# A gated graph layer and a normalised hop in one pass: new buffers for the prologue, and a rearranged exchange between ranges

### What is the reference?

```python
def layernorm(x): return (x - mean(x)) / sqrt(var(x) + 1e-5)

# layer 0
messages   = x @ W_msg + b_msg
q, k       = messages @ W_q, messages @ W_k
gates      = sigmoid(q @ k.T / sqrt(128) + gate_bias) * adj * adj
aggregated = gates @ messages
updated    = relu(concat([x, aggregated], 1) @ W_upd + b_upd)
x1         = layernorm(x + layernorm(updated) * ln_gamma + ln_beta)
# layer 1
a_hat = adj + eye
d     = rsqrt(sum(a_hat, -1))
h     = (a_hat * d[:, None] * d[None, :]) @ x1
out   = layernorm(x1 + relu(h @ W + b))
```

### Which lines change?

- The prologue's pieces lie in `sT`, the store of the sums, and no longer in two chunk buffers. All four chunk buffers take part from the start, their loads shared between the SyncE and ScalarE queues; `load_x(c)` comes at a fixed earlier step, 8 steps apart, in place of behind the stores of column c-1.
- `load_cols`, the exchange's load of transposed rows and of `x`, stands 20 steps ahead of the exchange in place of at it, and for column c waits for that column's store only.
- ScalarE copies the exchanged rows from PSUM to `rows_sb` at once (`rows_out`); moments and the first normalisation read SBUF. `y` goes back through PSUM in two halves of one bank each.
- The inverse roots of the degrees are made in the same Newton chain as those of the first normalisation (16 columns wide).
- Hops of the last column are not split; they read `y` from `y_rows` directly, in float32.
- `KEPT_BACK` goes from 12 to 8 chunks, `HOP_START` from 24 to 30, the exchange of the last range has steps of its own (`LAST`), and the finish's steps lie closer.

Renamed semaphores, their lists and the calls in the step loops are left out here.

```diff
--- before.py
+++ after.py
@@ -28,17 +28,18 @@
 SPLIT = 2
 SQR = 4
 LEAD = 3
-HOP_START = 24
-KEPT_BACK = 12
+HOP_START = 30
+KEPT_BACK = 8
 SPLIT_V = (1, 3)
 NAT = 4
-EARLY = 2 * NC
-
-MID = dict(evac0=-3, deg=0, evac1=1, deg_rd=1, cols=0, dinv=2, upd=3, relu=4, beta=4, rows=5, stat1=6, inv1=6,
-           norm1a=8, norm1b=9, gamma=9, affine=10, stat2=12, inv2=12, norm2a=14, norm2b=15, ya=16, yb=17, x1=16,
-           yhi=18, ylo=18, keep=19, yt=20, yadd=21)
+
+MID = dict(cols=-20, beta=-16, evac0=-3, deg=0, evac1=1, deg_rd=1, upd=3, relu=4, rows=5, rows_rd=6, stat1=7, inv1=8,
+           norm1a=12, norm1b=13, gamma=14, affine=16, stat2=18, inv2=18, norm2a=21, norm2b=22, ya=23, yb=24, x1=24,
+           yhi=25, ylo=25, keep=27, yt0=26, yadd0=27, yt1=28, yadd1=29)
+LAST = dict(MID, relu=3, rows=4, rows_rd=4, stat1=5, inv1=5, norm1a=7, norm1b=7, gamma=8, affine=9, stat2=10, inv2=10,
+            norm2a=12, norm2b=12, ya=13, yb=13, x1=13, yt0=15, yadd0=15, yt1=15, yadd1=16)
 HALVES = (range(KT // 2), range(KT // 2, KT))
-FIN = dict(res=-4, z=1, scale=2, bias=3, stat=4, inv=4, norm=5, out=6)
+FIN = dict(res=-4, z=1, scale=2, bias=2, stat=3, inv=3, norm=5, out=5)
 PRO = dict(xt=0, xt_rd=1, mt=1, mt_rd=2, m=2, m_rd=3, qhi=3, qlo=4, k=4, khi=5, klo=5, keep=6)
 
 
...
@@ -107,7 +108,7 @@
 
     def add_chunk(self, block, col):
         n = len(self.chunks)
-        buf = n % 2 if n < EARLY else n % NAT
+        buf = n % NAT
         older = [m for m, ch in enumerate(self.chunks) if ch.buf == buf]
         if older:
             assert self.tiles[self.chunks[older[-1]].last].v == V - 1
...
@@ -118,7 +119,7 @@
         t.hop = len(self.hops)
         if t.v == 0:
             self.visits.append(Visit(t.block, t.col, bank, t.hop, fused=not t.hop_only))
-        if t.v in SPLIT_V:
+        if t.v in SPLIT_V and t.col < NC - 1:
             t.split = len(self.splits)
             self.splits.append(t)
         self.hops.append(t)
...
@@ -211,15 +212,12 @@
         vec_all = sb("vec_all", [P, 3, D])
         bm_col, bu_col, gb_col, eps_col = (sb(n, [P, 1]) for n in ("bm_col", "bu_col", "gb_col", "eps_col"))
         dinv = sb("dinv", [P, NC * KT])
-        degs, root, sd, rstd, nmr = (sb(n, [P, KT]) for n in ("degs", "root", "sd", "rstd", "nmr"))
-        guess = sb("guess", [P, KT], I32)
+        root, sd, rs = (sb(n, [P, 2 * KT]) for n in ("root", "sd", "rs"))
+        nmr = sb("nmr", [P, KT])
         stats = sb("stats", [P, KT, 6])
         mv = sb("mv", [P, KT, 2])
 
-        def part(whole, i):
-            return whole[:, 4 * i:4 * i + 4, :].rearrange("p a b -> p (a b)")
-
-        in_h = [part(nat[2 + n // 4], n % 4) for n in range(8)]
+        in_h = [sT[:, n * CW:(n + 1) * CW] for n in range(8)]
         p_x, p_xT, p_mT = in_h[0:2], in_h[2:4], in_h[4]
         p_qhi, p_qlo = in_h[5].bitcast(F32R), in_h[6].bitcast(F32R)
         w_msg, w_q, w_k, w_qT, w_kT, w_g = (in_h[7][:, n * D:(n + 1) * D] for n in range(6))
...
@@ -291,8 +289,10 @@
                               src.rearrange("(c s) w -> s c w", s=BLK)).then_inc(nat_in[ch.buf], DMA)
 
         def at_mid(name, step):
+            if step == NC * RANGE + LAST[name]:
+                return NC - 1
             c, off = divmod(step - MID[name], RANGE)
-            return c - 1 if off == 0 and 1 <= c <= NC else None
+            return c - 1 if off == 0 and 1 <= c < NC else None
 
         def at_fin(name, step):
             c, off = divmod(step - FIN[name] - plan.last_col - 3, 4)
...
@@ -310,6 +310,9 @@
 
         def mid_ps(c):
             return lg[0] if c == NC - 1 else hop_ps
+
+        def yt(c, part):
+            return lg[1][:, bank(part)] if c == NC - 1 else hop_ps[:, bank(1)]
 
         fused_loads = [(rg, c) for rg in range(NC) for c in range(rg - 1)]
 
...
@@ -352,9 +355,7 @@
                              ).then_inc(yf_in[f % 2], DMA)
 
             def load_cols(c):
-                if c == 0:
-                    sp.wait_ge(xT_kept[0], DMA * NC // 2)
-                    sp.wait_ge(xT_kept[1], DMA * NC // 2)
+                sp.wait_ge(xT_kept[c % 2], DMA * (c // 2 + 1))
                 sp.wait_ge(x1_kept, DMA * c)
                 sp.wait_ge(y_rd, 2 * c)
                 sp.dma_start(rows_sb[:, :], xT_dram[:, col_at(c)]).then_inc(cols_in, DMA)
...
@@ -365,7 +366,7 @@
             def load_res(c):
                 if c == 0:
                     sp.wait_ge(x1_kept, DMA * NC)
-                    sp.wait_ge(ylo_rd, NC)
+                    sp.wait_ge(agg_done, GATES)
                 sp.wait_ge(zr_rd, max(0, c - 1))
                 sp.dma_start(f_res[c % 2], x1_dram[c]).then_inc(res_in[c % 2], DMA)
 
...
@@ -386,28 +387,22 @@
             for n, src in enumerate((ln_gamma, ln_beta, b1)):
                 sp.dma_start(vec_rows[:, n * D:(n + 1) * D], src.rearrange("(a d) -> a d", a=1)
                              ).then_inc(const_in, DMA)
-            load_chunk(sp, 0, (0, 2, 1, 3))
+            load_chunk(sp, 0, (0, 1))
             load_x(1)
-            load_chunk(sp, 1, (0, 2, 1, 3))
+            for n in range(1, NAT):
+                load_chunk(sp, n, (0, 1))
             for step in range(STEPS):
                 rg, at = divmod(step, RANGE)
                 for t in plan.tiles_of[step]:
                     if t.v == V - 1 and (n := plan.chunks[t.chunk].then) >= 0:
                         sp.wait_ge(turned, t.n + 1)
                         load_chunk(sp, n, (0, 1))
-                if step == RANGE - 1:
-                    sp.wait_ge(klo_rd, NC)
-                    sp.wait_ge(q_kept, DMA * 2 * (NC - 1))
-                    for p in range(2):
-                        sp.wait_ge(xT_kept[p], DMA * NC // 2)
-                    load_chunk(sp, EARLY + 2, (0, 2, 1, 3))
-                    load_chunk(sp, EARLY + 3, (0, 2, 1, 3))
                 if step == 1:
                     keep_chunk(0)
                 if (c := at_pro("keep", step - V)) is not None:
                     keep_chunk(c)
-                    if c + 1 < NC:
-                        load_x(c + 1)
+                if step % (2 * V) == 2 and 2 <= (c := step // (2 * V) + 2) < NC:
+                    load_x(c)
                 for f, (r, c) in enumerate(fused_loads):
                     if step == r * RANGE + V * (2 * (NC - r + c) - 2) + 5:
                         load_y(f)
...
@@ -486,41 +481,41 @@
                 op.then_inc(chain, 1)
                 pool.wait_ge(chain, links[0])
 
-            def rsqrt(dst, src, plus):
-                link(nc.gpsimd.tensor_scalar(root[:, :], src, plus, None, ALU.add))
-                link(nc.gpsimd.tensor_scalar(dst.bitcast(I32), root[:, :].bitcast(I32), -0.5, float(0x5F3759DF),
+            def newton(w):
+                y, work, x_ = rs[:, 0:w], sd[:, 0:w], root[:, 0:w]
+                link(nc.gpsimd.tensor_scalar(y.bitcast(I32), x_.bitcast(I32), -0.5, float(0x5F3759DF),
                                              ALU.mult, ALU.add))
                 for n in range(3):
-                    link(nc.gpsimd.tensor_tensor(sd[:, :], dst, dst, ALU.mult))
-                    link(nc.gpsimd.tensor_tensor(sd[:, :], sd[:, :], root[:, :], ALU.mult))
-                    link(nc.gpsimd.tensor_scalar(sd[:, :], sd[:, :], -0.5, 1.5, ALU.mult, ALU.add))
-                    link(nc.gpsimd.tensor_tensor(dst, dst, sd[:, :], ALU.mult))
-
-            def inverse():
-                rsqrt(rstd[:, :], mv[:, :, 1], EPS)
-                link(nc.gpsimd.tensor_scalar(sd[:, :], mv[:, :, 0], -1.0, None, ALU.mult))
-                return nc.gpsimd.tensor_tensor(nmr[:, :], sd[:, :], rstd[:, :], ALU.mult)
-
-            def invert_degrees(c):
-                pool.wait_ge(deg_rd, c + 1)
-                rsqrt(dinv[:, c * KT:(c + 1) * KT], degs[:, :], 1.0)
+                    link(nc.gpsimd.tensor_tensor(work, y, y, ALU.mult))
+                    link(nc.gpsimd.tensor_tensor(work, work, x_, ALU.mult))
+                    link(nc.gpsimd.tensor_scalar(work, work, -0.5, 1.5, ALU.mult, ALU.add))
+                    link(nc.gpsimd.tensor_tensor(y, y, work, ALU.mult))
+
+            def inverse(w, also=None):
+                link(nc.gpsimd.tensor_scalar(root[:, 0:KT], mv[:, :, 1], EPS, None, ALU.add))
+                newton(w)
+                if also is not None:
+                    link(nc.gpsimd.tensor_copy(also, rs[:, KT:2 * KT]))
+                link(nc.gpsimd.tensor_scalar(sd[:, 0:KT], mv[:, :, 0], -1.0, None, ALU.mult))
+                return nc.gpsimd.tensor_tensor(nmr[:, :], sd[:, 0:KT], rs[:, 0:KT], ALU.mult)
 
             def invert1(c):
                 pool.wait_ge(var1, c + 1)
+                pool.wait_ge(deg_rd, c + 1)
                 pool.wait_ge(x1_rd, 2 * c)
-                inverse().then_inc(inv1, 1)
+                inverse(2 * KT, dinv[:, c * KT:(c + 1) * KT]).then_inc(inv1, 1)
 
             def invert2(c):
                 pool.wait_ge(var2, c + 1)
                 pool.wait_ge(n_rd, 2 * (c + 1))
```

(102 more changed lines are left out.)

### What does the profiler show before the change?

One profiled execution on the slowest core, in us unless ns is written; L12 is line 12 of the kernel. 1 busy time (PEld: TensorE's weight loads), 2 busy tenths in 40 slices (PEclk: granted clock), 3 DMA queues, 4 the chain that ended last, 5 costly groups with the idle time before them and its releaser, 6 DMA issues. The chain is left out here.

```text
span 2840.9 us, 26367 instructions
## 1 busy us (share of the span) xinstructions
PE 2583.4 (91%) x8326; PEld 1562.2 (55%) x8326; DVE 1728.2 (61%) x1873; ACT 1464.2 (52%) x1668; POOL 2094.6 (74%) x1817
## 2 busy tenths in 40 slices
PE   6877779889999999999999999989999999888874
PEld 3544446555556565656665666655666556554543
DVE  4555657646766775676656666565566544546774
ACT  4544556546655655565546544564454645433333
POOL 5555668658887987798868877787787877657665
PEclk9988989989999999999999999999999999999997
DMA  8667989878899898989789998996888967668981
GB/s 233 195 165 211 256 188 229 204 178 200 234 226 221 210 260 197 218 210 251 198 214 211 236 228 203 226 213 182 224 209 227 205 165 175 137 144 239 290 227 40
DMA packets 494688, 588.29 MB, mean 207 GB/s; under 512 B 18387, under 2 KB 453334, under 8 KB 494550
## 3 DMA queue, kind: packets, MB, share of 16 engines
q10 hardware_dynamic: 237248, 310.68, 43.0%
q1 hardware_dynamic: 257302, 275.95, 39.7%
HBM read 548.54 MB, written 38.01 MB: 206 GB/s over the span
## 5 line engine op out<-in xcount | busy, mean ns | idle before, releaser
L955 DVE TENSOR_TENSOR sq<-lg,sq 128x1024 f32<-128x1024 f32 x512 | 624.0, 1219 | 837.6 <-ACT lg L629 837.2
L800 PE MATMUL lg<-q_sb,k_sb 128*128 128x512 f32 x3072 | 1005.5, 463 | 69.2 <-DVE sq L955 66.1
L948 DVE STREAM_TRANSPOSE adjT<-nat 128x1024 f32<-128x1024 f32 x800 | 959.6, 1224 | 103.7 <-DMA nat<-in_adj 103.4
L815 PE MATMUL acc<-sq,m_sb 128*128 128x512 f32 x2048 | 981.8, 602 | 0.0
L629 ACT ACTIVATE lg<-lg,gb_col 128x1024 f32<-128x1024 f32 x512 | 556.2, 1086 | 810.7 <-PE lg L800 787.8
L456 POOL TENSOR_TENSOR adj_lo<-adjT,adj_hi 128x1024 fp32r<-128x1024 f32 x256 | 606.3, 2376 | 311.3 <-ACT adj_hi L636 311.0
L800 PEld LDWEIGHTS lg<-q_sb,k_sb 128*128 128x128 f32 x3072 | 585.6, 191 | 417.4 <-issue 223.8
L450 POOL TENSOR_TENSOR degp<-degp,adjT 128x512 f32<-128x512 f32 x496 | 637.0, 1284 | 94.9 <-DVE adjT L948 53.8
L452 POOL TENSOR_TENSOR degp<-degp,adjT 128x512 f32<-128x512 f32 x496 | 636.1, 1282 | 38.9
L815 PEld LDWEIGHTS acc<-sq,m_sb 128*128 128x128 f32 x2048 | 393.4, 193 | 353.0 <-issue 319.6
L625 ACT ACTIVATE sq<-adjT 128x1024 f32<-128x1024 f32 x512 | 538.4, 1052 | 88.7 <-DVE adjT L948 75.8
(11 more groups left out here) (95 smaller groups left out, 717.2 us busy)
## 6 DMA issues: line engine op xcount, KB each, us to landing
nat<-in_adj SPq DMA_DIRECT2D x408, 512.0 KB, 7.1
nat<-in_adj ACTq DMA_DIRECT2D x392, 512.0 KB, 9.4
k_sb<-k_split ACTq DMA_DIRECT2D x56, 1024.0 KB, 9.2
m_sb<-messages ACTq DMA_DIRECT2D x56, 512.0 KB, 11.0
y_s<-y_split SPq DMA_DIRECT2D x21, 512.0 KB, 14.7
k_split<-k_sb SPq DMA_DIRECT2D x8, 1024.0 KB, 8.8
q_split<-nat SPq DMA_DIRECT2D x14, 512.0 KB, 10.3
q_sb<-q_split ACTq DMA_DIRECT2D x14, 512.0 KB, 14.6
```

The source lines that it names most:

```text
L800: last = nc.tensor.matmul(lg[g % 2][:, bank(slot)], k_sb[j % 2][:, kp, tile_at(2 * t.v + slot)], q_sb[:, qp, bank(h)], start=(kp == 0 and ...
L815: last = nc.tensor.matmul(acc[:, bank(h)], m_sb[j % 2][:, tile_at(2 * t.v + slot)], sq[g % SQR][:, bank(slot)], start=(at in (0, V) and sl ...
L948: nc.vector.transpose(adjT[t.n % RING][:, :].rearrange("p (k c s) -> p k c s", k=2, s=BLK), nat[ch.buf][:, :, 2 * t.v * BLK:(2 * t.v + 2) ...
L955: nc.vector.tensor_tensor(sq[g % SQR][:, :], lg[g % 2][:, :], sq[g % SQR][:, :], ALU.mult).then_inc(gated, 1)
```

### What were the times without the change?

| | |
|---|---|
| time, median of 3 runs | 2842.59 us (2838.69 to 2843.53) |
| the profiled execution | 2842.74 us, span 2840.9 us |
| busy: TensorE / GpSimd / VectorE / ScalarE | 91% / 74% / 61% / 52% |
| mean granted TensorE clock | 0.957 |
| data moved | 588.29 MB, mean 207 GB/s |
| VectorE turns of `adjT` (L948) | 800, mean 1224 ns |
| GpSimd `adj_lo` (L456) | 256, mean 2376 ns |

### Did it help?

Run time went down by 6.4%.

The changed kernel takes 2659.95 us (median of 4 runs, 2658.31 to 2664.95) against 2842.7 us: ratio 0.936, 95% interval 0.935 to 0.938. The profiled execution spans 2659.4 us.

A forecast was written before the change was run, and what follows sets the result against it. Savings were expected where TensorE is not full: prologue 40, first exchange 20, later exchanges 5, unsplit tail columns 41, moved hops 5, together 111 us off, so 2732 us, range 2690 to 2780.

The forecast's parts named there:

- Prologue: Range 0: asking for x earlier hides most of TensorE's 46.1 us of waits for its loads; 40 us off.
- First exchange: Exchange after range 0: transposed rows asked 20 steps earlier are there in time, ending a 22.1 us wait; 20 us off.
- Ranges 1 and 7: Range 1 gains the first exchange's 20 us; range 7 pays 25 us of TensorE time for sixteen hops from the tail.
- the copy out of PSUM: Later exchanges, TensorE nearly full: this copy and the joint chain give perhaps 5 us in all.
- Tail: After range 7: unsplit columns take 41 us off, and sixteen hops moved out save 30 us of loads.
- the unsplit columns: Tail: without the split on GpSimd and ScalarE a column takes 16.5 us, not 22.35; 41 us off over seven.
- The sixteen hops moved to range 7: From the tail: cost TensorE 25 us in range 7, save the tail 30 us of loads; 5 us off.
- Exchanges 2 to 6: Exchanges after the first, TensorE nearly full: copy out of PSUM and joint chain give perhaps 5 us.
- The rival of the prediction: Seven exchanges: denser hops and 1.1 us copies stall ScalarE and VectorE some 20 us each; about 2870 us; slower: chance 0.03.

### Why the forecast had the direction and missed the size

Some words first: the work is cut into eight ranges, 0 to 7, with an exchange between each two that turns sums into rows, and a tail at the end. Range 0 holds the prologue. The matrix comes in chunks of 2 MB through four buffers; a tile (a quarter of a chunk) is gated, or multiplied with the normalised rows `y`, which is a hop, or both. A split hop takes a high and a low part of its tile, the low one made by GpSimd.

The main cause of the 183 us is that loads which came too late in the kernel before now come in time, so that TensorE neither stands still for them nor works at 1.2 GHz in place of 2.4 GHz after the gaps; the unsplit last column is the second. Three kinds of wait behind DMA loads were undone or put back by themselves, and they account for about half of the gain: loads of x 54 us, rows behind 4 MB of chunks 19 us, and 18 us for the later start of each range's hops (step 30 of 64 in place of 24), which shortened the waits for chunks whose buffer came free too late. Keeping back fewer chunks brings another 18 us, in part by the same waits. Splitting the last column again costs 29 us. These were tried partly in the kernel before and partly in the changed one, so they need not add up exactly.

The step of the forecast that failed is the wait that it left out in ranges 1 and 7: it took them as full apart from one wait for the exchanged rows, and put VectorE's waits for matrix chunks at nothing. The four long ones were 70.4 us in these two ranges. TensorE's waits behind VectorE, 66.1 us over the whole kernel and 35.7 us of them in these two ranges, made the largest sum among its waits, larger than the two that the forecast counted (46.1 us for x and 22.1 us for the rows). Ranges 1 and 7 together became 55 us shorter, where the forecast had them 5 us longer; that is 60 of the 71 us by which the sum was short.

**Prologue: forecast -40 us, measured -46 us; right in cause, and close partly by luck.** The prediction took TensorE's 46.1 us of waits for x and held back 6 us, for other waits that would show in their place. With the x loads alone put back behind the stores, range 0 rose from 283.6 to 336.5 us and the kernel from 2660 to 2714 us. So in the changed kernel the early request alone brings 53 us of range 0, more than the waits of 44.8 us that it removes, because the clock came with it. The mean granted clock of range 0 is 0.99 with early loads and 0.91 with late ones, and TensorE's busy time for the same work 254.0 and 266.4 us. The rows around one of these waits show it: 0.67 in the 10 us with the wait and 0.81 in the next, in which TensorE was busy throughout. In the longest gap of the kernel before, 22 us at the first exchange, the clock granted from 350 to 360 us was 0.50, the level of 1.2 GHz. The Trainium skill (page "TensorE: Matmul & The Clock Gate", section "HAM oscillation — how this bites in real kernels") describes such a cycle, a wait for a load between pieces of work and each next piece started cold; here the six gaps, none over 10 us, and the two clocks agree with it. The change gives 7 us back at the very start: TensorE waits 15.5 us in place of 8.2 us for the small vectors. That 8 MB of chunks are now asked beside them, in place of 4 MB, is a likely reason, which no run tests. The forecast had neither the clock nor this wait, and the two nearly cancel.

**First exchange: forecast -20 us for asking the rows 20 steps earlier; the gain came, the reason was wrong.** With the load put back to the exchange in the changed kernel, only 3.1 us were lost and TensorE did not wait. What had made the rows late was the queue: the kernel before asked at the end of range 0 for two whole chunks, eight loads of 512 KB, directly ahead of the rows, and the issues then took up to 7.0 us each on SyncE (4.71 us for the rows, and 0.40 us with no such loads ahead of them). With only the rows put ahead of these eight loads, the kernel before lost its 22.1 us wait and 18.6 us of time: the rows were issued 32.6 us earlier, and landed after 12.3 in place of 18.1 us. In the changed kernel those loads don't exist at that place, since all four buffers are in use from the start. By the Trainium skill (page "DMA: Bandwidth & Descriptors", section "Queues, rings and completion order") each DMA engine consumes a queue's descriptors in ring order, and the shorter landing agrees; the larger part of the delay, the 32.6 us, passed on SyncE before the issue. The prediction had read the waiting line of the trace rightly and had not looked at what the same queue was sending in the 30 us before.

**Ranges 1 and 7: forecast -20 and +25 us, measured -43.5 and -11.5 us; a whole mechanism was missing.** In the kernel before VectorE waited four times, 15.7 to 18.5 us each, for a matrix chunk: twice in range 1 and twice in range 7, though the DMA was busy for 0.74 of range 7 only. The buffers are taken in strict turn, and in these two ranges a chunk with hops alone (four of its tiles over 16 steps) is consumed so slowly that its successor is asked for one tile before it is needed. The whole time of that load lies open, and it was a long one: the loads asked on ScalarE's queue at the first of the two waits in range 7 landed after 11.6 to 16.9 us, as eight loads of 512 KB were asked within 9 us and the DMA was full for some 20 us (share 1.09). With the eight hops of range 1 placed in its last eight steps, and nothing else altered, the two waits left in the changed kernel (21 us) vanished and it became 17.2 us faster, at a higher DMA share (1.05 against 0.96). The later start of the hops alone, in the kernel before, shortened range 1 by 13.7 and range 7 by 12.9 us. With the 17.1 us that the rows ahead of the burst gave in range 1, this leaves 12.7 of its 43.5 us without an experiment of their own. Keeping back 8 chunks in place of 12 gives range 7 six hop chunks and not two, so none lingers: the 25 us of TensorE work that the prediction added there did arrive (24.6 us of busy time), but the range grew by only 17.9 us, as gaps closed beside them.

Range 7 lost another 16.5 us (29.4 with twelve chunks kept back in both kernels, less the 12.9 that the hops' start explains). No run tests these by themselves, but the traces of the two kernels with twelve chunks kept back and the hops from step 30, the kernel before and the changed one, show where most of them went. In the kernel before, with the hops from step 30, TensorE stands still twice ahead of a hop, with no releaser named (total us, times, longest; then the pieces in order of time):

```profile
PE hop_ps L840 <- issue: 9.7, 2, 5.6
...
2231.65 1.52 ACT L651 ACTIVATE rows_sb<-hop_ps,nmr,rstd 128x128 f32<-128x128 f32 x4
2233.28 2.05 PE L840 MATMUL hop_ps<-adjT,y_f 128*128 128x512 f32 x2 [5.62 <-issue]
...
2296.03 1.18 DVE L1013 TENSOR_TENSOR sT<-hop_ps,sT 128x1024 f32<-128x1024 f32 x1
2297.46 2.05 PE L840 MATMUL hop_ps<-adjT,y_f 128*128 128x512 f32 x2 [4.08 <-issue]
```

Both times the hop begins 0.1 to 0.3 us after ScalarE or VectorE has finished with the exchange's values in `hop_ps`, the PSUM space that the hops also write, and the kernel's text has TensorE wait for just that. In the changed kernel, which copies the rows out of PSUM at once and sends `y` back in halves, range 7 has neither wait. TensorE's busy time there is also 6 us less (302.3 us against 308.3 us), at a clock of 1.00 in place of 0.97. So the copy out of PSUM, priced by the forecast as part of 5 us in all, is the likely source of some 10 us here, and the clock of some 6 us.

**Tail: forecast -71 us, measured -70.0 us; the cause is right, the match is partly luck.** Each column took 21.8 us on the mean (the forecast read one turn, 22.35 us), and takes 16.5 us now, as forecast. With the split alone put back, the distance rose to 20.8 us and the tail from 233.3 to 261.9 us, so 4.3 of the 5.3 us a column hung on the split. The split is thus worth 28.6 us, where the forecast gave the unsplit columns 41 us. The sixteen hops moved to range 7 took 32.4 us off the tail (30 forecast). The sum came out by some 9 us (303.3 - 32.4 - 28.6 - 233.3) that the forecast had no term for; the closer steps of the finish and of the last exchange may bring them, which no run tests.

**Exchanges 2 to 6: forecast -5 us, measured -10.2 us**, 5 us in each of ranges 2, 3 and 4, none in 5, and 5.4 us lost in range 6. No run tests where the gain of ranges 2 to 4 comes from. The rival of the prediction, stalls of some 20 us at each exchange from denser hops, is real but small: with the later start of the hops alone, range 6 of the kernel before became longer by 12.2 us and range 3 by 4.8 us, in an execution 6 us slower than the median. In range 6 both that kernel and the changed one show 7.3 us in two waits of hops for VectorE's sums, which the kernel before does not have.

### What carries over to other kernels?

When buffers are taken in strict turn, look for the slowest consumer in the ring: it sets how early its successor is asked for, and one slow chunk among fast ones exposed a whole load here, 15.7 to 18.5 us, in a range where the DMA was busy for 0.74 of the time. When a wait names a small load, read what its queue issued just before it; moving it ahead of a burst did here nearly all that was hoped of an earlier request (18.6 of 20 us). Read the list of TensorE's waits from its first row: a wait behind another engine may hide a late load for that engine. And price a gap of TensorE above its length when the granted clock around it is low, as closing it brings the clock back too.

### What did the runs show of the hardware?

The issue of a chunk load on SyncE, 0.49 us in the median, took up to 7.0 us, and that of the rows 4.7 us, while the queue was loaded with eight chunk loads and the DMA was fully busy (up to 275 GB/s); the last three of these matrix loads landed after 20 to 27 us, where 7.1 us is the median. Gaps made by late loads cost more than themselves: 44.8 us of waits for x lengthened range 0 by 52.9 us, with the granted clock at 0.91 in place of 0.99. TensorE's float32 hop tiles came back to back every 1.72 us in the last column, so that ten of them (40 matmuls) took 17.33 us without a gap, while VectorE turned the tiles for them in 1.22 us each.
